# Joining the second array of sums to the output ahead of the last two experts

## The edit

The second array is joined to `out` as soon as expert 61's add has landed. Experts 62 and 63 then both add to `out`: 62 after the join has landed, 63 after both halves of 62 have landed. Four new semaphores follow these adds, and GpSimd waits for those of expert 63 at the end.

```diff
+LAST_ADDS = 2
+ONE = E - LAST_ADDS
+assert ONE % 2 == 0
...
+        e_end = [[sem(f"{which}_added_{e}") for e in range(ONE, E)] for which in ("y", "second_y")]
...
             def add(e, h):
-                g.indirect_dma_start(sums[e % 2], listed(e, h), yb[h][e % U], None, bounds_check=N - 1, oob_is_err=False,
-                                     compute_op=ALU.add).then_inc(e_sc[e % 2], 16)
+                to, done = (sums[e % 2], e_sc[e % 2]) if e < ONE else (out, e_end[h][e - ONE])
+                g.indirect_dma_start(to, listed(e, h), yb[h][e % U], None, bounds_check=N - 1, oob_is_err=False,
+                                     compute_op=ALU.add).then_inc(done, 16)
+
+            def odd_sums_to_out():
+                for par in range(2):
+                    landed = pool.value_load(side[0:1, ONE - 2 + par:ONE - 1 + par], min_val=0, max_val=E)
+                    pool.wait_ge(e_sc[par], (ONE // 2 + landed) * 16)
+                    pool.sem_inc(s_past["pool"], 1)
+                rows = 4
+                g.dma_start(out[0:NPAD, :].rearrange("(a r) d -> a (r d)", r=rows),
+                            odd_out[0:NPAD, :].rearrange("(a r) d -> a (r d)", r=rows), accum_op=ALU.add,
+                            max_dma_last_dim=8192).then_inc(s_all, 16)
+
+            def added(e, r0, r1):
+                pool.wait_ge(e_end[0][e - ONE], 16)
+                with pool.If(r1 > r0):
+                    pool.wait_ge(e_end[1][e - ONE], 16)
+                    pool.sem_inc(s_past["pool"], 1)
...
             def add_both(e, r0, r1):
 
                 pool.wait_ge(e_yc[0], e + 2)
-                if e >= 2:
+                if e == ONE:
+                    pool.wait_ge(s_all, 16)
+                    pool.sem_inc(e_free, 1)
+                elif e > ONE:
+                    added(e - 1, r[e - 2], r[e - 1])
+                elif e >= 2:
...
-            for e in range(E - U - 1, E):
+            for e in range(E - U - 1, ONE):
                 add_both(e, r[e - 1], r[e])
-            for par in range(2):
-                landed = pool.value_load(side[0:1, E - 2 + par:E - 1 + par], min_val=0, max_val=E)
-                pool.wait_ge(e_sc[par], (E // 2 + landed) * 16)
-                pool.sem_inc(s_past["pool"], 1)
-            rows = 4
-            g.dma_start(out[0:NPAD, :].rearrange("(a r) d -> a (r d)", r=rows),
-                        odd_out[0:NPAD, :].rearrange("(a r) d -> a (r d)", r=rows), accum_op=ALU.add, max_dma_last_dim=8192).then_inc(s_all, 16)
+            odd_sums_to_out()
+            for e in range(ONE, E):
+                add_both(e, r[e - 1], r[e])
+            added(E - 1, r[E - 2], r[E - 1])
```

## The computation

```python
hg = jnp.einsum('ecd,efd->ecf', expert_in, w_gate)
hu = jnp.einsum('ecd,efd->ecf', expert_in, w_up)
expert_out = jnp.einsum('ecf,edf->ecd', jax.nn.silu(hg) * hu, w_down)
...
sparse = jax.ops.segment_sum(fg[:, None] * expert_out.reshape(-1, D), dst, num_segments=N + 1)[:N]
return shared_out + sparse.reshape(B, S, D)
```

## Where the time went without the edit

| | |
|---|---|
| runs | 849.39, 850.32, 852.17 us |
| median | 850.32 us |
| profiled execution: time | 852.16 us |
| profiled execution: span | 850.4 us |
| busy share of the span | TensorE 88%, VectorE 76%, ScalarE 62%, GpSimd 35% |
| mean granted TensorE clock | 0.954 of full speed |

### Profiler output for the unedited kernel

How to read it: one execution, slowest core, us unless ns; L and a number is a source line. 1 busy time by engine, 2 the same in 40 slices (tenths; PEclk the granted TensorE clock), 3 DMA queues, 4 the chain that set the end, 5 groups by cost and what they waited for, 6 DMA issues and landing times.

```text
span 850.4 us, 15563 instructions
## 1 busy us (share of the span) xinstructions
PE 750.2 (88%) x3719; PEld 598.0 (70%) x3720; DVE 647.5 (76%) x1402; ACT 526.9 (62%) x905; POOL 300.0 (35%) x206
## 2 busy tenths in 40 slices
PE   3699999988957999379999999999999999999970
PEld 2477767876746777267777888877888878888750
DVE  7899996888877999457978686688876787777920
ACT  6888863655341331147877677678776786768830
POOL 1000000000000000226757575658665665766530
PEclk9699999999998999679999999999999999999995
DMA  9200029000161000147999998899997999898726
GB/s 317 97 0 1 1 34 240 25 25 26 38 275 63 37 25 25 47 168 215 324 332 347 315 294 248 227 325 301 331 280 228 274 346 309 254 316 256 194 36 125
DMA packets 56398, 155.65 MB, mean 183 GB/s; under 512 B 12957, under 2 KB 13085, under 8 KB 55520
## 3 DMA queue, kind: packets, MB, share of 16 engines
q1 hardware_dynamic: 34336, 118.14, 38.0%
q0 software_dynamic: 22016, 37.00, 21.1%
HBM read 141.39 MB, written 35.30 MB: 208 GB/s over the span
## 4 chain that ended last, share of the span: by engine, by line
PE 61%; DVE 19%; issue 7%; DMA 5%; ACT 3%; DVEq 2%; POOLq 1%; ACTq 1%; POOL 0%
PE ps L773 37%; PE ps L599 9%; PE ps L622 5%; PE ps L558 4%; DVE w_lo L1545 4%; DMA xs<-beta 3%; PE ps L766 3%; DVE st L1324 2%; PE ps L786 1%; ACT w_hi L1021 1%; DMA xn<-t_rows,tokidx 1%; DVEq L99 1%; DVE xs L1351 1%; DVE zone L1348 1%; PE ps L587 1%
## 5 line engine op out<-in xcount | busy, mean ns | idle before, releaser
L475 POOL DMA_INDIRECT xn<-t_rows,tokidx x91 | 134.1, 1474 | 285.2 <-issue 256.9
L1545 DVE TENSOR_TENSOR w_lo<-wbufs,w_hi 128x1024 fp32r<-128x1024 f32 x192 | 228.9, 1220 | 7.5 <-issue 3.2
L1021 ACT ACTIVATE w_hi<-wbufs 128x1024 fp32r<-128x1024 f32 x192 | 190.3, 1075 | 0.0
L773 PE MATMUL ps<-w_hi,xt_hi 128*128 128x512 f32 x364 | 149.5, 411 | 10.9 <-DVE w_lo L1545 10.3
L773 PE MATMUL ps<-w_hi,xt_lo 128*128 128x512 f32 x364 | 143.0, 393 | 0.0
L773 PE MATMUL ps<-w_lo,xt_hi 128*128 128x512 f32 x364 | 142.7, 392 | 0.0
L479 POOL DMA_INDIRECT out<-t_t,tokidx x49 | 88.2, 1799 | 68.1 <-ACT t_t L1042 44.6
L1551 DVE TENSOR_TENSOR xt_lo<-ps,xt_hi 128x512 fp32r<-128x512 f32 x91 | 62.0, 688 | 60.9 <-ACT xt_hi L1026 60.7
L1042 ACT ACTIVATE t_t<-ps,kept 128x512 f32<-128x512 f32 x91 | 62.7, 689 | 64.8 <-PE ps L773 64.3
L479 POOL DMA_INDIRECT odd_sums<-t_t,tokidx x42 | 70.6, 1682 | 60.0 <-issue 43.2
L773 PEld LDWEIGHTS ps<-w_hi,xt_hi 128*128 128x128 f32 x364 | 68.9, 189 | 29.8 <-DVE w_lo L1545 13.5
(11 more groups left out here) (229 smaller groups left out, 1372.3 us busy)
## 6 DMA issues: line engine op xcount, KB each, us to landing
wbufs<-expert_w SPq DMA_DIRECT2D x64, 1536.0 KB, 9.9
odd_sums<-zrows SPq DMA_DIRECT2D x10, 256.0 KB
xs<-beta POOLq DMA_DIRECT2D x1, 2560.0 KB, 27.8
t_rows<-zone SPq DMA_DIRECT2D x10, 256.0 KB, 2.0
out<-xs SPq DMA_DIRECT2D x10, 256.0 KB, 2.0
out<-odd_sums POOLq DMA_DIRECT2D x1, 2560.0 KB, 15.3
xs<-x SPq DMA_DIRECT2D x1, 2304.0 KB
zone<-shared_gu SPq DMA_DIRECT2D x1, 2048.0 KB, 11.6
```

The source lines that it names most:

```text
L475: g.indirect_dma_start(gx[h][e % U], None, t_dram, listed(e, h), bounds_check=N - 1, oob_is_err=False).then_inc(done, 16)
L773: m = T.matmul(ps[:, bank, :], a[i][:, c, :], b[j][:, column + c * D:column + (c + 1) * D], start=(c == 0 and p == 0), stop=(c == chunks - ...
L1021: A.activation(w_hi[s % 2][:, cols], wbuf[s][:, cols], ACT.Copy).then_inc(e_wh, 1)
L1545: V.tensor_tensor(w_lo[s % 2][:, cols], wbuf[s][:, cols], w_hi[s % 2][:, cols].bitcast(F32), ALU.subtract).then_inc(e_wd if part == 2 else ...
```

## Expected

The bound was the final chain of GpSimd-started transfers, not TensorE or weights: join landing at 833.3 us, expert 62's adds at 839.6, expert 63's at 846.0, plus the 3.6 us tail, 849.6. Likeliest 849.5 us, range 847.2 to 852.2.

## On the chip

The kernel needs nearly the same time, 0.4% more.

The changed kernel took 854.66 us (median of 20 runs) against 852.1 us for the kernel before (20 runs), a ratio of 1.004 with a 95% interval from 1.0022 to 1.0058. By that ratio it is about 3.4 us slower (1.9 to 4.9); the two medians alone differ by 2.6 us, and single executions of one kernel lie up to 9.1 us apart. The forecast was 0.8 us faster.

What follows compares the result with a forecast made beforehand.

Steps and rivals of the forecast that it cites:

- the old 3.6 us from the last landing to the end: End of kernel: the same tail as before was assumed, 3.6 us after the last landing, giving an end at 849.6 us.
- expert 61's add lands: Start of the final chain: expert 61's add begins at 812.80 us and lands 4.6 us later, at 817.4.
- landing noticed, join issued: Before the join: GpSimd needs about 0.6 us to notice a landing and issue, so the join begins at 818.0.
- join: Joining the odd array to the output, moved ahead: takes 15.3 us and lands at 833.3 us.
- landing noticed, expert 62 begins: After the join lands: about 0.6 us on GpSimd, so expert 62's two adds begin at 833.9 us.
- expert 62's pair lands: Expert 62's two adds behind the join: 5.73 us, landing at 839.6 us.
- landing noticed, expert 63 begins: Between the two pairs of adds: about 0.6 us on GpSimd, so expert 63's begin at 840.2 us.
- expert 63's pair lands: Expert 63's two adds, last in the chain: 5.73 us, landing at 846.0 us.
- What the forecast said of the structure: Final chain: join leaves the end; its 13.5 us gain goes on one more pair, two more waits and join's length.
- The case named for a slower end: Final chain: second adds land in 4.6 us, four waits cost 1.1 us each; adds 1.4 and 2.0 us, giving 852.9.

## Afterwards

### Why the prediction was wrong

The main cause of the measured loss is GpSimd's drain, an instruction at the end of its program. The change makes GpSimd wait for the last adds, so the drain, 5.18 us long, starts only when the last data has landed. In the kernel before it began as the join was issued, ran beside it and ended 3.4 us after the join's landing. From the last landing to the end of the span it is therefore 5.5 us instead of 3.6. Two opposite edits show it: the old order with nothing changed but a wait of GpSimd for the join took 853.48 us against 850.73 (ratio 1.0037, 1.0017 to 1.0057), and the changed kernel with that last wait moved to SyncE took 851.91 us where the changed kernel took 854.43. The traces show it without the scatter of the times: in both kernels whose drain began ahead of the last landing, the end came 3.6 us after that landing, and in all four traces in which it began behind it, 5.5 us after, whatever the order of the transfers. The forecast had carried the old 3.6 us from the last landing to the end over to the new order. That is the step that failed, a term of the sum that measured 5.5 us.

Term by term, from the start of expert 61's add, in us, with the measured column taken from the changed kernel's trace:

| term | forecast | measured |
|---|---|---|
| expert 61's add lands | 4.6 | 4.58 |
| landing noticed, join issued | 0.6 | 0.62 |
| join | 15.3 | 15.25 |
| landing noticed, expert 62 begins | 0.6 | 0.96 |
| expert 62's pair lands | 5.73 | 6.43 |
| landing noticed, expert 63 begins | 0.6 | 0.93 |
| expert 63's pair lands | 5.73 | 5.7 |
| from there to the end of the span | 3.6 | 5.5 |
| sum | 36.8 | 40.0 |

- What the forecast said of the structure was right: counted from the start of expert 61's add, the join starts 13.5 us earlier and leaves the end of the chain, and adds with waits for landing come behind it and use the gain up. The forecast named one more pair and the join's own length as what the gain is spent on; as in its sum, it is both pairs and their two waits, 14.0 us in the trace, so that the last data lands 0.5 us later than before where 0.8 us earlier was forecast. With expert 62 adding to another array, which leaves its part out of the output but spares expert 63 the wait, the kernel took 851.45 us, 3.0 us less than the changed kernel beside it. The change therefore had no room to win, and 1.9 us more at the end made most of the loss.
- Expert 62's pair was priced by expert 63's. It took 0.7 us longer. Its stretch of the trace (833 to 840.8 us) moved 0.35 MB, against 0.28 MB for expert 63's (840.8 to 852 us). That more rows explain it is argued from this, not shown.
- The two waits behind the join cost 0.96 and 0.93 us instead of 0.6, together 0.7 us more. The 0.6 had come from the wait ahead of the join, a plain transfer, and there it held (0.62 us); these two stand ahead of indirect adds. In the trace 0.17 and 0.18 us pass from the landing to the first instruction of the add, with the counting of semaphores and, ahead of expert 63, a branch in between, and another 0.79 and 0.75 us from there to the start of the add's row. So what stands ahead of the add explains the smaller part; why an indirect add starts later after its first instruction is open.
- The case named for a slower end (longer landings and dearer waits, 852.9 us) had part of the mechanism, about 1.4 us of the 3.2 us that the sum missed, but not the drain, which is the other 1.9 us (small terms make up the rest). It raised four waits, where the sum holds three.

The traces put the loss at 40.0 - 37.6 = 2.4 us, 1.9 of them behind the last landing, inside the timed interval of 1.9 to 4.9 us. A small further loss may lie in the join: where it runs beside the end of the computation its landing took 15.2 us in one trace and 15.9 to 16.0 us in three, and 15.3 and 15.4 us in the two traces in which it runs last. That the computation is the reason is not shown.

### What to carry to other kernels

When the end of a kernel is reordered, the stretch from the last landing to the end of the span belongs to the engine that finishes last. Look at when each engine's final drain starts and ends before carrying that stretch over as a constant. Let the engine with the long drain finish its program early, and put the last wait on an engine whose drain is short; here that alone took 1.9 us out of the trace (2.5 us in the medians of the times, of which a little came from elsewhere). It does not hide the whole drain: 3.3 to 3.4 us of it still followed the last landing.

A transfer moved ahead of others gains only what the transfers then behind it don't spend: a join that began 13.5 us earlier did not quite pay for the two pairs of adds and two waits, 14.0 us together, that came behind it.

### What the runs showed of the hardware that was not expected

GpSimd's drain took 5.18 us in all four traces in which everything had landed when it started, whether the last transfers were indirect adds or one plain accumulating transfer. In the two traces where it started earlier it ended 3.3 to 3.4 us after the last landing. SyncE's took 7 ns, VectorE's 0.52 us, ScalarE's 0.72 us and TensorE's 2.5 to 2.7 us. What GpSimd does in its drain is not seen in these traces and stays open.

The Trainium skill, page "VectorE: DVE Perf Modes", section "The DRAIN you can't avoid", gives about 12 ns on all five engines for the boilerplate drains of a program's preamble and postamble. No run shows whether the drains at the end of these programs are among those it means; they stand on a line of kernel.py, and GpSimd's took 5,179 ns.

A GpSimd transfer's row in the timeline ends long before its data is there: 1.55 us against 4.58 us to landing for expert 61's add. The Trainium skill, page "Perfetto Trace Analysis", section "DMA Instruction — SWDGE (GPSIMD)", states that the profiled end is that of descriptor generation and not of the data movement. The trace agrees in that the row ends 3.0 us ahead of the landing; what GpSimd does in the row it does not show.
